# A chunk step's attention work in another order on TensorE, ScalarE and VectorE

## The chip, the cores and the metric

The kernel runs on one core of one Trainium2 chip. The metric is the device time of one execution in microseconds. Times of before and after are medians over several executions. A profile is one further execution, with its own time.

## What is computed

One layer of a language model tower over 4,096 tokens (two rows of 2,048): an embedding in two factors, attention, and a mixture of 48 experts. In attention the projections are laid out with the heads ahead of the positions, so by the letters of the einsum each token attends across its 16 heads: a score block is 16 by 16 for each token, and the softmax runs over 16.

```python
h = einsum('bsr,re->bse', A[x], B)                   # 64 -> 256 features
# attention, on layernorm(h)
Q, K, V = proj(Wq, bq), proj(Wk, bk), proj(Wv, bv)   # (n, 16 heads, s, 16)
attn = softmax(einsum('nqhd,nkhd->nhqk', Q, K) * scale)
h = h + einsum('nse,fe->nsf', einsum('nhql,nlhd->nqhd', attn, V), Wo) + bo
# experts, on layernorm(h): each of 48 takes its 128 best tokens
vals, idx = top_k((xf @ Wr.T).T, cap)
hh = gelu(einsum('ecd,esdm->ecsm', xf[idx], W1) + b1)
y = (einsum('ecsm,esmk->ecsk', hh, W2) + b2) * softmax(vals)
out = h + zeros.at[idx].add(y)
```

## The kernel before

The program gives every engine its own list of instructions, written out by hand, and orders the engines among each other by semaphores. There is no scheduler: what stands first in an engine's list runs first on it, and an instruction that waits holds all behind it on that engine.

The tokens are worked through in 8 chunks of 512. `embed_chunks` calls an engine's step function (`pe_step`, `act_step`, `dve_step`, `sp_step`) for c = 0 to 10. Step c holds the embedding of chunk c (while c < 8, the flag `front`), the projections to Q, K and V of chunk c - 1 (1 <= c <= 8, `proj`) and the attention of chunk c - 3 (c >= 3, `attend`; LAG is 3). So steps 3 to 7 hold all three, step 8 has no embedding, steps 9 and 10 have attention alone, and step 10 (`is_last`) also the first two output products of the next stage. After it come the output products with the second layer norm and the router, the choice of tokens, and the experts.

The parts of a step:

- Embedding: `rows_transpose` turns gathered rows (PE, L614), `rowsT_copy` copies them (DVE), `embed` multiplies with B (PE, L622), `h_copy` takes the result out of PSUM (ACT, L924); each for two halves j. `pair_stats` (DVE), `root` (ACT, L928, a square root, whose function table has to be loaded), `scale_rows` (DVE), `row_transpose` (PE, L628) and `xT_copy` (ACT, L933) make the normalised rows for the next step's projections.
- Projections: six halves n = 0 to 5, two each for Q, K and V. `proj_half(n)` is the product (PE, L655), `bias_half(n)` the copy with bias out of PSUM (ACT, L951 for n < 4, L955 in two pieces for n = 4, 5). There is one PSUM tile for them, `proj_ps`, so product n waits for copy n - 1. POOL stores each copy to DRAM.
- Attention, for two halves of 64 small products: `scores` (PE, L673) gives a half's scores; `less_max` (DVE, L1169 and L1172) takes the maximum and subtracts; `exponentials` (ACT, L962, again with a table load when another table was in use); `over_sums` (DVE, L1177, L1179, L1181) divides by the sums; `prob_transpose` (PE, L681); `prob_t_copy` (ACT, L971, two pieces); `value_product` (PE, L693); `attended` (DVE, L1186); `out_transpose` (PE, L702); `y_out`, called by `y_half` (ACT, L980).

SP loads K, Q and V of a later chunk from DRAM into the large tile `big`. The last K piece waits for a step's second scores, and Q and V stand behind it. L numbers are the lines of the kernel before; in the changed kernel lines behind the first edit are lower by one on ACT and DVE.

## Time and profile before

| | us |
|---|---|
| median of 3 runs | 637.01 (636.16 to 638.97) |
| profiled execution | 635.14 |
| its span in the trace | 633.3 |
| steps 3 to 7 in it | 122.57 |
| step 8 | 22.01 |
| step 9 | 21.81 |
| step 10 | 20.31 |

A step is counted from the start of its first scores (L673) in the chain of work to the start of the next step's (in the list of PE's instructions these scores start up to 0.08 us earlier, as the work ahead of them still drains). The steps follow each other at 59.40, 84.24, 108.19, 133.32, 157.68, 181.97, 203.98 and 225.79 us; what comes after step 10 starts at 246.10. The answers used below are: the page (busy time of each engine, and the chain of work that ended last), tables of busy time by stretch with the granted clock of TensorE, and the order of instructions in time on one engine, where brackets hold the idle time before an instruction and what ended it.

### The profile page before, as it was taken

The numbers are of one execution on the slowest core, as the hardware profiler recorded it, in microseconds if no ns is written. First come the engines' busy times: TensorE is split into PE (matmuls) and PEld (weight loads), VectorE is DVE, ScalarE is ACT, GpSimd is POOL, SyncE is SP. The second block draws the span as 40 slices with busy tenths as digits, with TensorE's granted clock in tenths as the row PEclk, the third lists the DMA queues.
The fourth block names the chain that finished last, engine by engine and source line by source line (L and its number), as shares of the span: only waits on it lengthen the run. The fifth ranks groups of instructions, "written<-read, shape, count | busy, mean of one in ns | idle before, by whom it ended". The sixth has DMA issues, their size and how long they took to land.

```text
span 633.3 us, 14853 instructions
## 1 busy us (share of the span) xinstructions
PE 518.2 (82%) x5314; PEld 426.4 (67%) x5314; DVE 309.4 (49%) x827; ACT 274.5 (43%) x628; POOL 235.6 (37%) x248
## 2 busy tenths in 40 slices
PE   2578898898898688998000799999999999999993
PEld 0324567576676576665000699999999999999992
DVE  6321654746633455778998334333433333343431
ACT  1333767767776244454100244443443444434441
POOL 7735442542311121333000434544444444435422
PEclk9965999999998899999655699999999999999997
DMA  3248846547546413676997169999999999983222
GB/s 101 52 143 235 189 116 186 159 118 193 156 122 163 93 55 116 216 231 194 347 387 266 53 201 281 302 281 283 288 283 288 284 296 288 290 232 51 42 27 25
DMA packets 115826, 120.85 MB, mean 191 GB/s; under 512 B 58688, under 2 KB 79040, under 8 KB 115776
## 3 DMA queue, kind: packets, MB, share of 16 engines
q1 hardware_dynamic: 100352, 90.25, 45.9%
q0 software_dynamic: 15424, 29.90, 19.6%
q8 instruction: 36, 0.59, 0.4%
q14 instruction: 14, 0.11, 0.1%
HBM read 88.66 MB, written 31.46 MB: 190 GB/s over the span
## 4 chain that ended last, share of the span: by engine, by line
PE 76%; DVE 12%; ACT 5%; issue 4%; DMA 1%; POOLq 0%; POOL 0%; DVEq 0%; ACTq 0%
PE att_ps L842 27%; PE att_ps L693 9%; PE proj_ps L855 7%; PE att_ps L673 7%; PE proj_ps L713 5%; PE proj_ps L655 4%; DVE y_t L1280 3%; PE bank L622 3%; PE bank L832 3%; ACT prob_t L971 2%; PE att_ps L779 2%; PE proj_ps L863 2%; PE bank L876 2%; ACT big L951 1%; PE att_ps L702 1%
## 5 line engine op out<-in xcount | busy, mean ns | idle before, releaser
L842 PE MATMUL att_ps<-work,big 128*128 128x128 f32 x1536 | 188.8, 277 | 0.0
L842 PEld LDWEIGHTS att_ps<-work,big 128*128 128x128 f32 x1536 | 182.6, 193 | 1.4 <-issue 0.2
L1093 ACT ACTIVATE work<-att_ps,y_t 128x128 f32<-128x128 f32 x384 | 109.4, 368 | 149.8 <-PE att_ps L842 149.8
L593 POOL DMA_INDIRECT out<-work,y_t x48 | 76.0, 1583 | 133.8 <-DVE work L1383 44.6
L579 POOL DMA_INDIRECT work<-xn_dram,y_t x48 | 47.5, 989 | 73.0 <-DVE y_t L1341 55.2
L1370 DVE TENSOR_SCALAR work<-proj_ps,y_t 128x128 f32<-128x128 f32 x96 | 29.3, 347 | 92.5 <-PE proj_ps L855 92.5
L511 POOL DMA_DIRECT2D qkv_dram<-big x48 | 26.9, 560 | 108.8 <-ACT big L951 54.9
L693 PE MATMUL att_ps<-big,prob_t 128*32 128x64 f32 x1024 | 53.8, 386 | 14.8 <-ACT prob_t L971 14.8
L693 PEld LDWEIGHTS att_ps<-big,prob_t 128*32 128x32 f32 x1024 | 47.7, 148 | 20.8 <-issue 11.2
L1378 DVE TENSOR_SCALAR work<-proj_ps,y_t 128x256 f32<-128x256 f32 x48 | 23.2, 484 | 62.7 <-PE proj_ps L863 46.4
L855 PE MATMUL proj_ps<-work,big 128*64 128x128 f32 x768 | 52.5, 279 | 0.0
L673 PE MATMUL att_ps<-big 128*32 128x64 f32 x1024 | 47.9, 372 | 0.0
L655 PE MATMUL proj_ps<-work 64*128 64x256 f32 x192 | 38.6, 483 | 10.4 <-ACT big L951 9.4
L673 PEld LDWEIGHTS att_ps<-big 128*32 128x32 f32 x1024 | 43.4, 179 | 2.3 <-issue 1.4
L855 PEld LDWEIGHTS proj_ps<-work,big 128*64 128x64 f32 x768 | 40.9, 136 | 5.8 <-issue 0.2
L538 POOL TENSOR_TENSOR work<-work,b_sb 128x512 f32<-128x512 f32 x16 | 21.4, 1341 | 62.2 <-DMA out<-work 27.7
L951 ACT ACTIVATE big<-proj_ps,bqkv_sb 128x512 f32<-128x512 f32 x32 | 36.5, 1139 | 12.3 <-PE proj_ps L655 11.6
L655 PEld LDWEIGHTS proj_ps<-work 64*128 64x128 f32 x192 | 16.3, 208 | 34.1 <-ACT big L951 17.0
L492 POOL DMA_INDIRECT rows_sb<-A,ids_sb x32 | 31.4, 980 | 9.9 <-issue 8.7
L1131 DVE BATCH_NORM_STATS2 bn<-work 128x6 f32<-128x256 f32 x64 | 27.1, 464 | 16.1 <-ACT work L924 15.6
L622 PE MATMUL bank<-b_sb,work 128*128 128x512 f32 x32 | 23.0, 808 | 7.5 <-DVE work L1126 7.5
L1169 DVE TENSOR_REDUCE row_max<-att_ps 128x32 f32<-128x512 f32 x16 | 11.3, 703 | 36.5 <-PE att_ps L673 36.5
(155 smaller groups left out, 669.6 us busy)
## 6 DMA issues: line engine op xcount, KB each, us to landing
big<-W SPq DMA_DIRECT2D x48, 1024.0 KB, 6.2
qkv_dram<-big POOLq DMA_DIRECT2D x48, 256.0 KB, 3.0
big<-qkv_dram SPq DMA_DIRECT2D x192, 64.0 KB, 3.1
big<-W SPq DMA_DIRECT2D x48, 256.0 KB, 7.8
work<-h_dram SPq DMA_DIRECT2D x16, 256.0 KB, 3.0
out<-work SPq DMA_DIRECT2D x16, 256.0 KB, 3.0
xn_dram<-work SPq DMA_DIRECT2D x16, 256.0 KB, 2.2
h_dram<-work POOLq DMA_DIRECT2D x28, 128.0 KB, 3.3
```

Source lines behind the costliest of these rows:

```text
L492: pool.indirect_dma_start(out=rows_sb[:, k, :], out_offset=None, in_=A, in_offset=bass.IndirectOffsetOnAxis(ap=ids_sb[:, col:col + 1], axis=0)
L579: pool.indirect_dma_start(out=xg[:, e % 4, :], out_offset=None, in_=xn_dram, in_offset=bass.IndirectOffsetOnAxis(ap=tok_idx[:, e:e + 1], a ...
L593: pool.indirect_dma_start(out=out, out_offset=bass.IndirectOffsetOnAxis(ap=rows, axis=0), in_=y_sb[:, e % 4, :], in_offset=None, compute_o ...
L622: pe.matmul(bank[0][:, :], rowsT[:, :], b_sb[:, :], start=True, stop=True).then_inc(s_h, 1)
L655: last = pe.matmul(proj_ps[:, k, 0:E], bw_sb[r, n * P:(n + 1) * P], xaT[r, cp, :, :].rearrange("p j t -> p (j t)"), start=True, stop=True)
L673: last = pe.matmul(att_ps[32 * q:32 * q + 32, 2 * cp + half, at:at + 4 * H], q_op[:, :, g], k_bd[cp][:, :, g], start=True, stop=True)
L693: last = pe.matmul(att_ps[32 * q:32 * q + 32, 2 * cp + half, at:at + 4 * D], prob_t[:, half, be, 2 * q + a, :, :].rearrange("p b h -> p (b ...
L713: last = pe.matmul(bank[2 + k][:, n * E:(n + 1) * E], att_sb[k][:, h, n, :], wo_sb[:, h, :], start=(h == 0), stop=(h == NH2 - 1))
L842: last = pe.matmul(h_bank[2 * k + half][:, q * P:(q + 1) * P], w1[:, h, ss, mh * P:(mh + 1) * P], xgT[:, k, h * P:(h + 1) * P], start=(h = ...
L855: last = pe.matmul(bank[2 + k][KO * v:KO * v + KO, h * P:(h + 1) * P], w2[:, ss, mh, :], act[:, k, MH * ss + mh, :], start=(mh == 0), stop ...
L951: sc.activation(to.rearrange("p (a t) -> p a t", a=2), proj_ps[:, :, 0:E], ACT.Identity, bias=bqkv_sb[:, n:n + 1]).then_inc(s_qkv_sb, 1)
L1093: last = sc.activation(act[:, k, n, :], h_bank[2 * k + half][:, q * P:(q + 1) * P], ACT.Gelu, bias=b1_sb[:, bass.ds(e * SUB * MH + n, 1)])
```

## The change

Only the order of calls in the three step functions changes; no instruction is added or taken away by the text.

- PE: the first half's probability transposes move from behind projection half 2 to directly behind the second half's scores. The first value product then stands behind projection half 1. Projection halves 2 and 3 stand together behind the second half's transposes. Half 4 moves behind the second value product and the first output transposes, half 5 to the very end.
- ACT: the copy of the first transposes follows the first exponential, ahead of the second `h_copy`; bias copy 2 moves behind the second half's exponential and copy; the root stands ahead of bias copy 3; the output copies stand ahead of bias copies 4 and 5.
- DVE: the first half's sums and division move ahead of the second `rowsT_copy` and the second half's maximum.

```diff
 pe_step:
+                if attend:
+                    prob_transpose(c - LAG, 1 - cp, 0)
                 if front:
                     embed(c, 1)
                 proj_half(1)
-                proj_half(2)
-                if attend:
-                    prob_transpose(c - LAG, 1 - cp, 0)
-                proj_half(3)
                 if attend:
                     value_product(c - LAG, 1 - cp, 0)
                     prob_transpose(c - LAG, 1 - cp, 1)
-                proj_half(4)
+                proj_half(2)
+                proj_half(3)
                 if attend:
                     value_product(c - LAG, 1 - cp, 1)
-                if attend:
                     out_transpose(c - LAG, 1 - cp, 0)
+                proj_half(4)
                 if front:
                     row_transpose(c)
-                proj_half(5)
                 if attend:
                     out_transpose(c - LAG, 1 - cp, 1)
+                proj_half(5)
 act_step:
                 if attend:
                     exponentials(c - LAG, 0)
+                if attend:
+                    prob_t_copy(c - LAG, 1 - cp, 0)
                 if front:
                     h_copy(c, 1)
                 bias_half(1)
-                bias_half(2)
                 if attend:
                     exponentials(c - LAG, 1)
-                    prob_t_copy(c - LAG, 1 - cp, 0)
-                bias_half(3)
-                if attend:
                     prob_t_copy(c - LAG, 1 - cp, 1)
+                bias_half(2)
                 if front:
                     root(c)
+                bias_half(3)
                 if is_last(c):
                     root2(0, 0)
+                y_half(0)
                 bias_half(4)
-                y_half(0)
                 if front:
                     xT_copy(c, cp)
+                y_half(1)
                 bias_half(5)
-                y_half(1)
 dve_step:
                     pair_stats(c, 0)
+                if attend:
+                    over_sums(c - LAG, 0)
+                if front:
                     rowsT_copy(c, 1)
                 if attend:
                     less_max(c - LAG, 1 - cp, 1)
-                    over_sums(c - LAG, 0)
```

On PE, in a full step, from the second half's scores to the step's last product. "x32" and so on count the instructions in a row; a projection half is "x2". Before:

```order
 L673 MATMUL att_ps<-big 32x64 x32
 L622 MATMUL bank<-b_sb,work 128x512
 L655 MATMUL proj_ps<-work 128x256 x4
 L681 MATMUL att_ps<-ident,prob_xn 128x128 x4
 L655 MATMUL proj_ps<-work 128x256 x2
 L693 MATMUL att_ps<-big,prob_t 32x64 x32
 L681 MATMUL att_ps<-ident,prob_xn 128x128 x4
 L655 MATMUL proj_ps<-work 128x256 x2
 L693 MATMUL att_ps<-big,prob_t 32x64 x32
 L702 MATMUL att_ps<-ident,prob_xn 128x128 x4
```

And now, in the same place:

```order
 L673 MATMUL att_ps<-big 32x64 x32
 L681 MATMUL att_ps<-ident,prob_xn 128x128 x4
 L622 MATMUL bank<-b_sb,work 128x512
 L655 MATMUL proj_ps<-work 128x256 x2
 L693 MATMUL att_ps<-big,prob_t 32x64 x32
 L681 MATMUL att_ps<-ident,prob_xn 128x128 x4
 L655 MATMUL proj_ps<-work 128x256 x4
 L693 MATMUL att_ps<-big,prob_t 32x64 x32
 L702 MATMUL att_ps<-ident,prob_xn 128x128 x4
 L655 MATMUL proj_ps<-work 128x256 x2
```

The transposes (L681) stand ahead of the embedding product, two projection halves stand between the second transposes and the second value product, and one more has gone behind it.

On ACT, in a full step, from the first bias copy to the root. L951 is a bias copy, L962 an exponential, L971 the copy of the transposed probabilities, L924 the copy of h. Before:

```order
L951 ACTIVATE big<-proj_ps,bqkv_sb 128x512
L962 ACT_TABLE_LOAD
L962 ACTIVATE prob_xn<-prob_xn 128x512
L924 ACTIVATE work<-bank 128x512
L951 ACTIVATE big<-proj_ps,bqkv_sb 128x512 x2
L962 ACTIVATE prob_xn<-prob_xn 128x512
L971 ACTIVATE prob_t<-att_ps 64x32x16 x2
L951 ACTIVATE big<-proj_ps,bqkv_sb 128x512
L971 ACTIVATE prob_t<-att_ps 64x32x16 x2
L928 ACT_TABLE_LOAD
```

And now (each line number lower by one):

```order
L950 ACTIVATE big<-proj_ps,bqkv_sb 128x512
L961 ACT_TABLE_LOAD
L961 ACTIVATE prob_xn<-prob_xn 128x512
L970 ACTIVATE prob_t<-att_ps 64x32x16 x2
L923 ACTIVATE work<-bank 128x512
L950 ACTIVATE big<-proj_ps,bqkv_sb 128x512
L961 ACTIVATE prob_xn<-prob_xn 128x512
L970 ACTIVATE prob_t<-att_ps 64x32x16 x2
L950 ACTIVATE big<-proj_ps,bqkv_sb 128x512
L927 ACT_TABLE_LOAD
```

What is ahead of the first exponential stays, with its table load. The second exponential has the first half's copy ahead of it, and one bias copy fewer.

## Rows read from the trace of the kernel before

**Rows 1.** The page: busy time of each engine; shares of the chain that ended last.

```profile
PE 518.2 (82%) x5314; PEld 426.4 (67%) x5314; DVE 309.4 (49%) x827; ACT 274.5 (43%) x628; POOL 235.6 (37%) x248
...
PE 76%; DVE 12%; ACT 5%; issue 4%; DMA 1%; POOLq 0%; POOL 0%; DVEq 0%; ACTq 0%
```

**Rows 2.** Busy time by stretch: length, engines, granted clock, DMA share, GB/s.

```profile
59.40:181.97 122.57, 109.03 (x1524) 79.85 (x1525) 69.62 (x130) 86.13 (x110) 45.96 (x66) 0.99 0.61 161
181.97:203.98 22.01, 18.91 (x300) 14.69 (x303) 8.01 (x12) 15.18 (x19) 3.23 (x6) 0.92 0.51 141
203.98:225.79 21.81, 15.66 (x276) 13.55 (x277) 7.75 (x12) 6.57 (x10) 4.78 (x4) 0.92 0.44 101
```

**Rows 3.** PE in order of time, step 6: start, duration, work [idle before].

```profile
133.25 3.04 PE L673 MATMUL att_ps<-big 128*32 128x64 f32 x64
...
138.36 3.01 PE L673 MATMUL att_ps<-big 128*32 128x64 f32 x64
141.30 1.12 PE L622 MATMUL bank<-b_sb,work 128*128 128x512 f32 x2
...
143.85 0.70 PE L655 MATMUL proj_ps<-work 64*128 64x256 f32 x4 [0.79 <-ACT big L951]
144.62 0.66 PE L681 MATMUL att_ps<-ident,prob_xn 128*128 128x128 f32 x4
...
147.03 3.50 PE L693 MATMUL att_ps<-big,prob_t 128*32 128x64 f32 x64 [0.99 <-ACT prob_t L971]
...
152.40 3.15 PE L693 MATMUL att_ps<-big,prob_t 128*32 128x64 f32 x64 [0.65 <-ACT prob_t L971]
...
157.61 3.05 PE L673 MATMUL att_ps<-big 128*32 128x64 f32 x64
```

**Rows 4.** ACT in order of time, the same step.

```profile
138.03 1.10 ACT L951 ACTIVATE big<-proj_ps,bqkv_sb 128x512 f32<-128x512 f32 x1
139.15 1.28 ACT L962 ACT_TABLE_LOAD   x1
140.44 1.00 ACT L962 ACTIVATE prob_xn<-prob_xn 128x512 f32<-128x512 f32 x1
...
145.18 0.62 ACT L962 ACTIVATE prob_xn<-prob_xn 128x512 f32<-128x512 f32 x1
145.70 1.18 ACT L971 ACTIVATE prob_t<-att_ps 64x512 f32<-64x512 f32 x2
...
156.17 1.05 ACT L980 ACTIVATE y_t<-att_ps 128x512 f32<-128x512 f32 x1 [1.25 <-PE att_ps L702]
157.02 0.43 ACT L933 ACTIVATE work<-bank 128x256 f32<-128x256 f32 x1
157.33 1.14 ACT L955 ACTIVATE big<-proj_ps,bqkv_sb 128x256 f32<-128x256 f32 x2
```

**Rows 5.** DVE in order of time, the same step.

```profile
142.78 0.68 DVE L1177 TENSOR_REDUCE row_sum<-prob_xn 128x32 f32<-128x512 f32 x1
...
143.88 0.69 DVE L1181 TENSOR_TENSOR prob_xn<-prob_xn,row_sum 128x512 f32<-128x512 f32 x1
...
146.94 3.20 DVE L1181 TENSOR_TENSOR prob_xn<-prob_xn,row_sum 128x512 f32<-128x512 f32 x1
```

**Rows 6.** L951: all 24 (min/median/max ns); six beside first value products; those products.

```profile
L951 ACT ACTIVATE big<-proj_ps,bqkv_sb x24: 687/894/3694, 64.4 to 193.7; 128x512 f32<-128x512 f32 x24
...
193.60:196.00 2.40, 2.22 (x1) 0.50 0.68 166
sum 17.05, ACT 15.88; mean ACT 2.65
...
sum 17.40, PE 16.83 PEld 15.07; mean PE 3.37 PEld 3.01
```

**Rows 7.** PE in order of time, step 9.

```profile
212.96 0.93 PE L681 MATMUL att_ps<-ident,prob_xn 128*128 128x128 f32 x4 [3.25 <-DVE prob_xn L1181]
215.27 3.84 PE L693 MATMUL att_ps<-big,prob_t 128*32 128x64 f32 x64 [1.38 <-ACT prob_t L971]
```

## The prediction

> **What bounds the kernel now.** I read the page first. TensorE is busy 82% of the span, and the chain that ended last lies on it for 76% [rows 1]. The change touches only the eleven chunk steps at the start, so I cut that part into steps: the five full ones (steps 3 to 7: embedding, projection and attention together) take 122.57 us, 24.51 us each; then come step 8 (no embedding, 22.01), step 9 (attention alone, 21.81) and step 10 (attention and two output products) [rows 2]. PE is busy 109.03 of those 122.57 us: 21.8 us of work and 2.7 us of idle time in each full step. Nothing behind the steps can absorb a delay, since what follows waits for the last chunk. So a step costs what PE works plus what it waits.
>
> I take the step that starts at 133.32 as the template and give all times as offsets from the start of its first scores. Its waits are three: 0.79 for a bias copy of ACT, 0.99 before the first value product and 0.65 before the second, both for ACT's copy of the transposed probabilities [rows 3]. These 2.43 us are all that "other work while ACT copies" can win per step.
>
> **The change, part by part (steps 3 to 7).**
>
> *The first half's transposes straight behind the second half's scores.* The second scores start at 5.04 and end at 8.0 [rows 3]. The transposes need the first half normalised. ACT's first exponential ends at 8.12: it stands behind a copy of h, a bias copy of 1.10 and a table load of 1.28, and the change moves none of these [rows 4]. Three DVE operations follow, from 142.78 to 144.57, 1.79 us [rows 5]. Today they begin 1.34 us after the exponential's end, behind the second half's maximum and subtraction; the change takes them ahead of these, so they can end at 8.12 + 0.05 + 1.79 = 9.96. PE stands from 8.0 to 10.0: a new wait of 2.0 us. Before, the second embedding product (1.06) and two projection halves filled that time [rows 3]. The transposes end at 10.6, the embedding product at 11.7 (its input copy on DVE, now behind the normalisation, is done by then), one projection half at 12.3.
>
> *First value product.* ACT copies the transposes in 1.18 us [rows 4], 10.65 to 11.85, under the embedding product: the 0.99 wait is gone. The product starts at 12.35 instead of 13.7. The five of today average 3.37 us [rows 6]; that of the template is 3.50 [rows 3]. It ends at 15.7.
>
> *The second half's softmax.* Its scores were ready at 8.0, but on DVE its maximum now stands behind the first half's sums, and on ACT its exponential stands behind that half's copy, the second copy of h and bias copy 1. The bias copy starts at 12.5, together with the value product. Its price is the doubtful term. Today a bias copy starts at the very start of this product in six steps and takes 2.65 us on average, where the shortest of all 24 such copies takes 0.69 and the longest, one of the six, 3.69 [rows 6]; in the template DVE's multiply, also started there, takes 3.20 instead of 0.69 [rows 5]. Bounds: 0.69 and 3.69; I take 2.65, since its rows are of the same copy beside the same product. So it ends at 15.15, the exponential (0.62 [rows 4]) at 15.8, the three DVE operations at 17.65. PE idles from 15.7 to 17.7, a wait of 2.0 which has no counterpart today: there the transposes follow the value product at once. At the bounds the transposes start at 16.4 (copy 0.69, exponential 1.00 as beside the scores [rows 4], and DVE 0.4 slower for the same reason) and at 18.5 (copy held for 3.69).
>
> *Second value product.* Transposes to 18.3, ACT's copy to 19.55. One projection half runs beside it to 18.95. The next needs bias copy 2, which stands behind ACT's copy: 19.55 + 0.7 = 20.3, a wait of 1.37, and ends at 21.0. Here the "other work" is itself waiting for ACT. The 0.65 wait is gone, the product runs 21.05 to 24.4, with the same 3.37.
>
> *The end of the step.* Today the next step's scores start 2.1 us after the second value product's end (155.55 to 157.61 [rows 3]). Now a projection half is moved here, and the last one needs bias copy 4, which stands behind the output copy: transposes 0.6, output copy 0.85 (156.17 to 157.02), bias copy pair 1.14, last half 0.63, row transpose 0.2 [rows 4], in sum 3.4. The next scores start at 27.8. Against 24.51 that is +3.3 a step, +16.5 over five. As idle time: 2.0 + 2.0 + 1.4 + 0.4 + 0.1 against 2.7, the same +3.2. With the bounds: +1.9 a step (+9.5) and +4.5 (+22.5).
>
> *Moved at no cost.* POOL stores each chunk's projections as bias copies come; the last one ends 1.5 us into the next step, as late as today's by 0.7, and its loads by SP feed a step later. SP's loads of K, Q and V go by the second scores, whose offset is unchanged. The root's table load (1.28) now stands before bias copy 3; it is covered by the second value product, and would cost its 1.28 if that cover were gone. In steps 1 and 2, without attention, the reorder moves one short root past one copy, with nothing on PE's path that is worth a term.
>
> **Steps 8 to 10.** Step 8 has the same chain without the embedding product: scores end at 6.6, transposes wait until 8.8, value product at 10.7, bias copy (2.22 there today) to 13.0, transposes at 15.5, second value product at 18.8, next scores at 25.3 against 22.0: +3.3 (+1.9 and +4.1 at the bounds). Step 9 has nothing but attention. PE waits 3.25 us for the first normalisation [rows 7], and there DVE's new order gives back the 1.34 us that the first sums now stand behind: -1.3; the second half's chain fits under the value product. In step 10 the two output products fill that wait, so nothing is won, and the exponential now runs beside the value product: between 0 and +1, I take +0.2.
>
> **Sum.** 16.5 + 3.3 - 1.3 + 0.2 = +18.7 us. The profiled execution took 635.14 us (span 633.3), so 653.8; the median of the three runs is 637.01, 1.9 above it. I forecast 654.5. Bounds on the profiled execution: 9.5 + 1.9 - 1.3 = +10, hence 645; 22.5 + 4.1 - 1.3 + 1 = +26, hence 662.
>
> **Rivals.**
> 1. *The order as above, but no slowing beside the value product.* The bias copy takes its 0.69 us and the second transposes wait 0.7 us instead of 2.0. +10 us, 646. For it: the same copies take 0.69 when no product starts beside them. Against it: the six that did average 2.65 [rows 6].
> The Trainium skill (SBUF — State Buffer, section on the two separate sides) has PE, ACT and the VectorE's own port pair never waiting for each other, and DMA unable to slow an engine. By that rule this rival is the outcome; the traced 3.69 us copy speaks against the rule here.
> 2. *The clock falls too.* In step 8 of today, after 4 us of thin work behind the second scores, the granted clock of the value product is 0.50 (1.2 GHz) [rows 6]; in step 9 the transposes take 0.93 instead of 0.66 us and the product 3.84 [rows 7]. The new gaps come at that very place in every full step. Price: 0.27 + 0.47 us for these two, up to 1.7 for an embedding product (1.06) and a projection half (0.66) that take double: about 2.2 a step, +11 on top of 18.7, 665. Against it: today's full steps have three waits between those two products' ends as well, and their mean clock is 0.99 [rows 2].
> The Trainium skill (TensorE: Matmul & The Clock Gate, on how oscillation bites) has gaps of idle time put the clock to half; the row of step 8 agrees.
> 3. *Faster.* All three ACT waits are covered and nothing new appears: 5 x 2.43 + 1.3 = 13.4 us less, 622. It takes the first half normalised by offset 8.0 and bias copy 2 done before the second transposes. It decides at a sum of waits under 2.7 us a step; the first wait alone is 2.0 by today's rows, as the exponential ends at 8.12.
> 4. *No change.* The first exponential is 2 us earlier (ACT not late with its table load), and no slowing: 27.8 - 2.0 - 1.3 = 24.5, within a microsecond or two of today, about 637. The queue ahead of the exponential is unmoved, so little speaks for it.
>
> **How the numbers follow.** Forecast (648 to 662) 0.60; rival 1 0.17; rival 2 0.13; rival 3 0.04; rival 4 0.06. From 644 to 667 all of the first three lie, with the unknown copy's bounds; what is left out is 0.10 of rivals 3 and 4 and the upper tail of rival 2. 0.5% is 3.2 us, about what a measurement of this kernel can tell from no change. Slower 0.90, same 0.06, faster 0.04.
>
> **What would show it.** Right: full steps of 27 to 28.5 us; PE's transposes behind the second scores wait some 2 us for DVE's multiply; the second ones again; a projection half waits over 1 us for the bias copy; the waits for the probability copy gone; a bias copy of 2 to 3.7 us beside the first value product; step 9 shorter by 1.3. Wrong: an exponential ending before 7 us, a bias copy of 0.7 us there, steps below 26 us, or a clock under 1.00 in the full steps.

## The result, and the profile after

| | before | after |
|---|---|---|
| median | 637.43 us (4 runs) | 664.82 us (4 runs, 664.04 to 665.58) |
| ratio | | 1.0439, 95% interval 1.0415 to 1.0463 |
| profiled execution, its span | 635.14, 633.3 us | 664.04, 662.2 us |
| PE busy in the full steps | 109.03 of 122.57 us | 116.03 of 145.42 us |
| a full step (mean of five) | 24.51 us | 29.08 us |
| step 8 | 22.01 us | 26.89 us |
| step 9 | 21.81 us | 21.26 us |
| start of step 10 to the first transposes of the next stage | 22.01 us | 23.94 us |

The changed kernel is slower by 27 us, 4.4%. The forecast was 18.7 us slower, 654.5. The direction holds. The time lies above the range of 648 to 662 that the forecast gave a chance of 0.60, and inside the wider range of 644 to 667 only because that range took in rival 2. The size does not hold. The page of the changed kernel, busy time and chain, answers to [rows 1]:

```profile
PE 526.7 (80%) x5314; PEld 429.8 (65%) x5314; DVE 307.4 (46%) x827; ACT 283.7 (43%) x628; POOL 234.7 (35%) x248
...
PE 67%; DVE 15%; ACT 9%; issue 6%; DMA 1%; POOL 0%; POOLq 0%; DVEq 0%; ACTq 0%
```

The chain that ended last has moved from PE (76% to 67%) to DVE (12 to 15), ACT (5 to 9) and the time between a release and a start (4 to 6). The same stretches as in [rows 2], in the changed kernel (length, busy time of PE, PE's weight loads, DVE, ACT and POOL, granted clock, DMA share, GB/s):

```profile
59.83:205.25 145.42, 116.03 (x1523) 82.52 (x1526) 66.27 (x130) 91.71 (x110) 45.48 (x66) 0.87 0.49 131
205.25:232.14 26.89, 20.71 (x300) 15.75 (x303) 7.93 (x12) 16.13 (x18) 3.26 (x7) 0.87 0.42 119
232.14:253.40 21.26, 15.18 (x277) 13.27 (x279) 8.37 (x12) 7.52 (x10) 3.99 (x4) 0.84 0.53 131
```

The five full steps grew by 22.85 us. 15.85 of them are idle time of PE (29.39 against 13.54), and 7.0 are PE's busy time, which grew from 109.03 to 116.03 with the same instructions: the granted clock of the stretch is 0.87 instead of 0.99. Step 8 adds 4.88, step 9 gives back 0.55, and step 10 with the start of the next stage adds 1.93.

PE in one full step of the changed kernel, in order of time, which answers to [rows 3] (start, duration, work, and in brackets the idle time before it with what ended it):

```profile
122.61 3.01 PE L673 MATMUL att_ps<-big 128*32 128x64 f32 x64
127.60 0.66 PE L681 MATMUL att_ps<-ident,prob_xn 128*128 128x128 f32 x4 [1.98 <-DVE prob_xn L1180]
128.10 1.51 PE L622 MATMUL bank<-b_sb,work 128*128 128x512 f32 x2
129.54 1.23 PE L655 MATMUL proj_ps<-work 64*128 64x256 f32 x4
130.69 3.67 PE L693 MATMUL att_ps<-big,prob_t 128*32 128x64 f32 x64
136.57 0.66 PE L681 MATMUL att_ps<-ident,prob_xn 128*128 128x128 f32 x4 [2.20 <-DVE prob_xn L1180]
...
139.22 1.23 PE L655 MATMUL proj_ps<-work 64*128 64x256 f32 x4 [1.36 <-ACT big L950]
140.38 3.12 PE L693 MATMUL att_ps<-big,prob_t 128*32 128x64 f32 x64
```

There are three waits, at the places and nearly of the sizes that were forecast: 1.98, 2.20 and 1.36 us. The two waits for ACT's probability copy, 0.99 and 0.65 us in [rows 3], are gone, as the change meant. What was not in the sum is the length of the work between: in this step the embedding product takes 1.51 us instead of 1.12 (1.02 to 1.92 in the five), and two of the projection halves 1.23 instead of 0.70. The small products are not longer: those of L693 were busy for 33.90 us in the five steps, 33.76 before. ACT beside the first value product, which answers to [rows 4]:

```profile
130.81 3.10 ACT L950 ACTIVATE big<-proj_ps,bqkv_sb 128x512 f32<-128x512 f32 x1 [0.57 <-PE proj_ps L655]
133.44 1.24 ACT L961 ACTIVATE prob_xn<-prob_xn 128x512 f32<-128x512 f32 x1
```

The bias copy is slowed, and so is the exponential behind it: 1.24 instead of 0.62 us.

### The profile page after: what moved, and what is told of

Read it like the earlier page. It is cut to its first block, busy times and chain, and to the rows that moved or that the text cites. A ratio compares the mean times of both kernels' runs of the same rounds, so it can differ in the third digit from the quotient of the medians.

```text
span 662.2 us, 14853 instructions
## 1 busy us (share of the span) xinstructions
PE 526.7 (80%) x5314; PEld 429.8 (65%) x5314; DVE 307.4 (46%) x827; ACT 283.7 (43%) x628; POOL 234.7 (35%) x248
## 3 DMA queue, kind: packets, MB, share of 16 engines
q0 software_dynamic: 15424, 29.90, 18.7%
## 4 chain that ended last, share of the span: by engine, by line
PE 67%; DVE 15%; ACT 9%; issue 6%; DMA 1%; POOL 0%; POOLq 0%; DVEq 0%; ACTq 0%
PE att_ps L841 26%; PE proj_ps L854 7%; PE proj_ps L655 5%; PE proj_ps L713 5%; PE att_ps L693 4%; PE att_ps L673 4%; DVE y_t L1281 3%; PE bank L622 3%; PE bank L831 3%; ACT big L950 2%; ACT prob_xn L961 2%; PE att_ps L778 2%; DVE row_sum L1176 2%; PE att_ps L681 2%; DVE prob_xn L1180 2%
## 5 line engine op out<-in xcount | busy, mean ns | idle before, releaser
L693 PE MATMUL att_ps<-big,prob_t 128*32 128x64 f32 x1024 | 54.5, 391 | 5.5 <-ACT prob_t L970 5.5
L693 PEld LDWEIGHTS att_ps<-big,prob_t 128*32 128x32 f32 x1024 | 48.3, 158 | 13.6 <-issue 10.5
L655 PE MATMUL proj_ps<-work 64*128 64x256 f32 x192 | 43.7, 541 | 15.5 <-ACT big L950 12.8
L1379 DVE TENSOR_SCALAR work<-proj_ps,y_t 128x256 f32<-128x256 f32 x48 | 23.2, 484 | 62.8 <-PE proj_ps L862 48.9
L950 ACT ACTIVATE big<-proj_ps,bqkv_sb 128x512 f32<-128x512 f32 x32 | 43.4, 1355 | 11.5 <-PE proj_ps L655 11.0
L673 PE MATMUL att_ps<-big 128*32 128x64 f32 x1024 | 47.9, 372 | 0.0
L655 PEld LDWEIGHTS proj_ps<-work 64*128 64x128 f32 x192 | 18.3, 234 | 41.8 <-ACT big L950 19.1
L673 PEld LDWEIGHTS att_ps<-big 128*32 128x32 f32 x1024 | 43.4, 179 | 2.5 <-issue 1.4
L538 POOL TENSOR_TENSOR work<-work,b_sb 128x512 f32<-128x512 f32 x16 | 21.1, 1317 | 63.4 <-DMA out<-work 27.8
L1130 DVE BATCH_NORM_STATS2 bn<-work 128x6 f32<-128x256 f32 x64 | 30.1, 512 | 26.1 <-ACT work L923 25.5
L970 ACT ACTIVATE prob_t<-att_ps 64x512 f32<-64x512 f32 x32 | 18.9, 592 | 45.0 <-PE att_ps L681 44.8
L681 PE MATMUL att_ps<-ident,prob_xn 128*128 128x128 f32 x64 | 11.3, 302 | 28.6 <-DVE prob_xn L1180 28.6
```

The costliest lines, as they stand in the source:

```text
L655: last = pe.matmul(proj_ps[:, k, 0:E], bw_sb[r, n * P:(n + 1) * P], xaT[r, cp, :, :].rearrange("p j t -> p (j t)"), start=True, stop=True)
L673: last = pe.matmul(att_ps[32 * q:32 * q + 32, 2 * cp + half, at:at + 4 * H], q_op[:, :, g], k_bd[cp][:, :, g], start=True, stop=True)
L693: last = pe.matmul(att_ps[32 * q:32 * q + 32, 2 * cp + half, at:at + 4 * D], prob_t[:, half, be, 2 * q + a, :, :].rearrange("p b h -> p (b ...
L950: sc.activation(to.rearrange("p (a t) -> p a t", a=2), proj_ps[:, :, 0:E], ACT.Identity, bias=bqkv_sb[:, n:n + 1]).then_inc(s_qkv_sb, 1)
L1130: dve.bn_stats(bn6[:, n, :], src[:, n, :]).then_inc(m_bn, 1)
```

## The experiments

The medians above are of several runs. Each kernel below has one execution, unless an interval stands beside it, and executions of the kernel before ranged from 634.06 to 640.04 us, so a whole differing by 3 us says little. The mean length of the five full steps, read from the first scores of step 3 to those of step 8 in each trace, is the sharper measure.

**1. The second exponential ahead of the slowed copy.**

```diff
                     prob_t_copy(c - LAG, 1 - cp, 0)
+                    exponentials(c - LAG, 1)
                 if front:
                     h_copy(c, 1)
                 bias_half(1)
                 if attend:
-                    exponentials(c - LAG, 1)
                     prob_t_copy(c - LAG, 1 - cp, 1)
```

> The changed kernel with one move on ACT: the second half's exponential stands ahead of the second copy of h and bias copy 1, so that it runs before the first value product starts. Theory A (the new time is the order's chain: the second half's softmax is held behind the bias copy that is slowed beside the value product): the wait of PE before the second transposes falls from about 2.2 us to under 0.5 in each full step, a full step from 29.1 to about 27 us, the whole by 10 to 13 us to about 653. Theory B (what was missed is TensorE's clock, which falls after thin stretches whatever ACT does): the waits go as A says, but products at half speed stay, step about 27.3. Rival C (the second transposes wait for DVE and its load, not for the exponential's place): no change, step 29.

Measured: 661.76 us, a full step of 28.61. The exponential did go ahead (0.63 us, done before the product), and yet the second transposes still waited 1.56 us (1.00 to 2.61 in the five steps). DVE in that step:

```profile
130.02 2.53 DVE L1130 BATCH_NORM_STATS2 bn<-work 128x6 f32<-128x256 f32 x2 [1.73 <-ACT work L923]
...
132.76 0.91 DVE L1176 TENSOR_REDUCE row_sum<-prob_xn 128x32 f32<-128x512 f32 x1
```

The two statistics of the embedding, 0.75 us elsewhere, take 2.53 beside the value product, and the second half's sums stand behind them. A expected a step of 27. It named the right stretch, but one engine too few: ACT's order was only a part of the link.

**2. The same, and on DVE the sums ahead of the statistics.**

```diff
-                if front:
-                    pair_stats(c, 1)
                 if attend:
                     over_sums(c - LAG, 1)
+                if front:
+                    pair_stats(c, 1)
```

> The run with the second exponential ahead on ACT, and on DVE the second half's sums ahead of the second pair's statistics too, so that nothing of the second softmax stands behind work that is slowed beside the value product. Theory A: the DVE sums start beside the value product about 1.3 us after it and at worst take 1.8 us more, so the wait before the second transposes is under 0.5 us instead of 1.56 to 2.2; a step of 27 to 27.5, the whole about 655. Rival (the sums are themselves held to the product's end, as the multiply was in the kernel before): the wait stays over 1 us and the step at 28.3 or more.

Measured: 654.75 us, a full step of 26.97, 2.1 us less than the change's. PE's second transposes follow the product at once:

```profile
128.08 3.10 PE L693 MATMUL att_ps<-big,prob_t 128*32 128x64 f32 x64
131.11 0.66 PE L681 MATMUL att_ps<-ident,prob_xn 128*128 128x128 f32 x4
```

It is the same in all five steps. The second wait is thus shown to come from work placed ahead of the second softmax on both engines, which is slowed beside the product. PE's busy time in the five steps did not fall with it (115.72 us, clock 0.90; in the change 116.03 and 0.87).

**3. Idle transposes in the waits.**

```diff
+            def fill():
+                for _ in range(11):
+                    pe.transpose(bank[1][:, 3 * P:4 * P], ident[:, :], ident[:, :])
                 if attend:
+                    fill()
                     prob_transpose(c - LAG, 1 - cp, 0)
...
                     value_product(c - LAG, 1 - cp, 0)
+                    fill()
                     prob_transpose(c - LAG, 1 - cp, 1)
```

> The changed kernel with 11 idle transposes of the identity into unused columns of a PSUM bank ahead of the first and of the second probability transposes (about 1.6 us of work in each of the two waits of 2.0 and 2.2 us, so it should fit inside them). Theory A (waits alone): no change, 664 within 2 us, since the waits end when they did. Theory B (the clock falls because of the gaps, and costs 1.2 to 1.5 us a full step): granted clock 1.00 in the full steps instead of 0.88 and 0.82, the embedding product back from 1.35 to 1.06 us and projection halves from 1.2 to 0.66, a step of 27.7, the whole 6 to 8 us less, about 657.

Measured: 655.48 us, a full step of 27.76, granted clock of the stretch 0.96. PE in a step:

```profile
150.97 1.43 PE L719 MATMUL bank<-ident 128*128 128x128 f32 x11
153.12 0.66 PE L681 MATMUL att_ps<-ident,prob_xn 128*128 128x128 f32 x4 [0.72 <-DVE prob_xn L1186]
153.61 1.02 PE L622 MATMUL bank<-b_sb,work 128*128 128x512 f32 x2
154.56 0.70 PE L655 MATMUL proj_ps<-work 64*128 64x256 f32 x4
```

The transposes start when they did (what was wait is now filler and 0.72 us of wait), and the work behind runs at full speed again. Work that computes nothing made the kernel 9 us faster in this one execution; 6.6 of it (5 x 1.32) are in the full steps. This is the clock's price, and B's number. In busy time: 122.36 us in the five steps, less 5 x 2.85 us of filler, is 108.1, the 109.03 of [rows 2] within 1 us.

**4. Both together.**

> The run before it with the 11 idle transposes in each of the two waits added. If clock and chain are two separate causes, their gains add: 1.3 us a step for the clock and 1.5 for the chain, a step of 26 to 26.4, the whole 646 to 649; the idle transposes before the second probability transposes may cost up to 1 us a step where no wait is left. If they are one cause (the clock falls because of the second wait alone), the fill brings nothing more than the move: 655.

The edits are those of 2 and 3. Measured: 657.27 us, a full step of 26.73, clock 0.99. The expected 26 to 26.4 was missed, and the gains don't add: 0.24 us a step on top of experiment 2 instead of 1.3. Without the fillers (14.2 us) PE was busy for 107.0 us in the five steps, 8.7 less than in experiment 2, so the clock's part is won, 1.7 us a step. But where the second wait is gone the second filler (1.42 us) stands on the path itself and costs most of that. So the causes are separate, while this remedy for the one pays only where there is a wait to fill.

**5. The loads taken away from the value product.**

```diff
                 sp.wait_ge(s_qkv_st[cp][1], 16 * (c // 2 + 1))
+                wait_from_first(sp, s_pv, 2 * (c - 1) + 1)
                 for u in range(8):
```

> The changed kernel, with SP's loads of Q and V held until the first value product of the step is done, so that little DMA traffic runs beside that product. Theory C1 (ACT's copy beside the value product is slow because of PE's reads and the loads together): bias copy 1 falls from about 2.6 us to 1.0 to 1.4, the full step by 1 to 1.5 us, the whole to about 658. Theory C2 (PE's reads alone slow it): bias copy 1 stays at 2.2 us or more, the whole stays at 664. In either case the product itself may shorten from 3.5 to 3.1 us if the loads delay it.

Measured: 664.8 us, a full step of 29.07. Busy time beside the first value product of two steps (length, PE, weight loads, DVE, ACT, POOL, clock, DMA share, GB/s), in which ACT does the copy of h and the bias copy, or the bias copy and the exponential:

```profile
159.90:162.40 2.50, 2.50 (x50) 2.30 (x50) 0.05 (x1) 2.48 (x3) 0.00 (x0) 1.00 0.00 0
190.35:193.00 2.65, 2.65 (x55) 2.65 (x59) 1.68 (x4) 2.65 (x2) 0.00 (x0) 0.82 0.03 6
```

And the same places in the changed kernel, with the loads where they were:

```profile
158.70:161.25 2.55, 2.55 (x50) 2.36 (x50) 0.01 (x1) 2.53 (x3) 0.00 (x0) 1.00 0.60 123
189.30:191.90 2.60, 2.60 (x54) 2.60 (x58) 1.30 (x4) 2.58 (x2) 0.00 (x0) 0.88 0.40 87
```

The DMA share is 0.00 and 0.03 instead of 0.60 and 0.40, and the copies are as slow as before: the copy of h takes 2.39 us in the first (2.48 in the change), the bias copy 2.60 in the second (2.62). POOL does nothing there either. C1 falls, C2 holds: the loads have no visible part in it.

**6. The value product on neighbouring columns, after the change.** The product reads another 64 columns of the same tile, so the attention's values are not the reference's.

```diff
-                                             v_bd[cp][:, :, 32 * a + 4 * (4 * half + be) + q], start=True, stop=True)
+                                             v_bd[cp][:, 32 * a + 4 * (4 * half + be) + q, :], start=True, stop=True)
```

> The changed kernel, but the value product reads 64 neighbouring columns of V's tile instead of 64 columns that lie 256 bytes apart; the attention's values are therefore not the reference's, the amount of work is the same. The choice of tokens sees other data, so only the steps' times count, not the whole. Theory D1 (the wide steps of PE's reads are what slows ACT and DVE beside them): bias copy 1 at 0.7 to 0.9 us, the exponential behind it at 0.62 instead of 1.24, full steps of 27 us. Theory D2 (any reads of PE do it): bias copy 1 still 2.2 us or more, steps of 29.

Measured: a full step of 25.39. PE, then ACT and DVE beside it:

```profile
123.82 1.10 PE L693 MATMUL att_ps<-big,prob_t 128*32 128x64 f32 x64
```

```profile
124.15 0.68 ACT L950 ACTIVATE big<-proj_ps,bqkv_sb 128x512 f32<-128x512 f32 x1
124.72 0.63 ACT L961 ACTIVATE prob_xn<-prob_xn 128x512 f32<-128x512 f32 x1
```

```profile
124.28 0.75 DVE L1130 BATCH_NORM_STATS2 bn<-work 128x6 f32<-128x256 f32 x2 [1.07 <-ACT work L923]
```

The product takes 1.10 us instead of 3.1 to 3.7, and neither ACT nor DVE is slowed. D1 holds. Some ACT and DVE work now runs behind the short product rather than beside it, but the bias copy lies wholly beside it (124.15 to 124.83, the product ends at 124.92), and the statistics overlap it for 0.6 us. The product itself in the five steps, first in the changed kernel, then here (length, PE, weight loads, clock, DMA share, GB/s):

```profile
59.83:205.25 145.42, 33.90 (x640) 29.95 (x640) 0.87 0.49 131
60.35:187.28 126.93, 15.60 (x640) 13.69 (x640) 0.84 0.58 152
```

That is 3.66 us less a step, which is the whole gain of 3.69. Where the clock was 0.50 the short product took 1.93 us, where it was 1.00 it took 1.10. The second transposes still wait 1.49 to 2.36 us here, since the product that the second softmax ran beside is shorter too. So this run shows what slows ACT and DVE; it does not say that a step would gain if the slowing alone went.

**7. The same edit in the kernel before.**

> The kernel before, its value product reading 64 neighbouring columns of V's tile instead of columns 256 bytes apart; the attention's values are not the reference's, and only the times of the steps count. The product should take 1.1 us instead of 3.4 and DVE's multiply and ACT's bias copy beside it 0.69 instead of 2.7: if both go to the path, a full step is 24.5 - 4.5 = 20.0 us; if the waits for ACT take back what the shorter product gives (it covers the bias copies and sums today), 21 to 22.

The first product of a step, and what ACT and DVE do beside it:

```profile
93.56 1.10 PE L693 MATMUL att_ps<-big,prob_t 128*32 128x64 f32 x64 [0.99 <-ACT prob_t L971]
```

```profile
93.44 0.69 ACT L951 ACTIVATE big<-proj_ps,bqkv_sb 128x512 f32<-128x512 f32 x1
93.47 0.69 DVE L1181 TENSOR_TENSOR prob_xn<-prob_xn,row_sum 128x512 f32<-128x512 f32 x1
```

The order is that of the kernel before, and the bias copy and the multiply start 0.1 us ahead of the product as they did there. They take 0.69 us each, instead of 3.16 and 3.20 in the step of [rows 4] and [rows 5], which confirms D1 with no instruction moved.

Measured: a full step of 21.22 us against 24.51; one of the five, of 22.9, has a 1.25 us gap in the second product that nothing in the trace releases. The waits of 0.79, 0.99 and 0.65 us stay as in [rows 3], and a new one of 0.67 appears before the turn of the normalised rows, for DVE. The second guess holds: PE's busy time falls by 4.1 us a step (the product alone by 4.5, from 33.76 to 11.25 over five steps), and 0.8 of that comes back as idle time. In the kernel before, too, the way V is read costs more than all waits of a step together: 3.3 us in each full step.

**8. The first transposes one place later.**

```diff
-                if attend:
-                    prob_transpose(c - LAG, 1 - cp, 0)
                 if front:
                     embed(c, 1)
                 proj_half(1)
+                if attend:
+                    prob_transpose(c - LAG, 1 - cp, 0)
+                proj_half(2)
                 if attend:
                     value_product(c - LAG, 1 - cp, 0)
                     prob_transpose(c - LAG, 1 - cp, 1)
-                proj_half(2)
                 proj_half(3)
 act_step:
                     exponentials(c - LAG, 0)
-                if attend:
-                    prob_t_copy(c - LAG, 1 - cp, 0)
                 if front:
                     h_copy(c, 1)
                 bias_half(1)
                 if attend:
+                    prob_t_copy(c - LAG, 1 - cp, 0)
                     exponentials(c - LAG, 1)
+                bias_half(2)
+                if attend:
                     prob_t_copy(c - LAG, 1 - cp, 1)
-                bias_half(2)
```

> The changed kernel's idea with the first transposes one place later: on PE they stand behind the second embedding product and projection half 1, with half 2 between them and the value product, half 3 behind the second transposes; ACT and DVE follow (copy of h, bias copy 1, copy of the transposes, second exponential, bias copy 2). Theory A (the first wait comes from asking for the normalisation 2 us too early): the wait before the first transposes falls from 2.0 us to about 0.3 and the clock stays at 1.00 up to there, while the second exponential still falls beside the value product and leaves a wait of 1.5 to 2.5 us before the second transposes; a full step of 25.6 to 26.5, the whole 645 to 650. Rival (the place of the transposes does not matter, any order with the first sums ahead costs as much): step 28 to 29, the whole 660.

Measured: 654.91 us, a full step of 27.47. The expectation missed. The transposes' wait is gone, but a wait as long stands one instruction ahead of them, and the second transposes still wait 0.68 to 1.43 us:

```profile
124.24 2.08 PE L622 MATMUL bank<-b_sb,work 128*128 128x512 f32 x2 [2.23 <-DVE work L1125]
...
127.41 0.70 PE L681 MATMUL att_ps<-ident,prob_xn 128*128 128x128 f32 x4
```

The embedding product waits 2.23 us (2.16 to 2.24 in the five steps) for DVE's copy of the turned rows (L1125), and that copy stands behind the first half's sums, which wait for ACT's exponential. In the change itself this link is hidden, because the transposes ahead of the product wait for the same sums. That this copy is the link is theory F of the next two runs.

**9. That copy put back ahead of the sums.**

```diff
                     pair_stats(c, 0)
+                    rowsT_copy(c, 1)
                 if attend:
                     over_sums(c - LAG, 0)
-                if front:
-                    rowsT_copy(c, 1)
```

> The run with the transposes one place later, with DVE's second copy of the turned rows put back ahead of the first sums. Theory F: the embedding product waits no more (2.2 us a step gone), the transposes wait about 0.3, the clock stays at 1.00; the second exponential is still slowed beside the value product and leaves 1 to 1.5 us of wait; a full step of 24.8 to 25.6 instead of 27.5, the whole 640 to 645. Rival (another link holds the first half, the table load or the copy of h): the wait appears elsewhere and the step stays above 26.5.

Measured: 645.76 us, a full step of 25.61, 1.86 less than in 8. The embedding product waits no more, the first transposes 0.24 to 0.38 us. The second ones wait 1.05 to 1.84:

```profile
121.42 0.66 PE L681 MATMUL att_ps<-ident,prob_xn 128*128 128x128 f32 x4 [0.38 <-DVE prob_xn L1180]
123.46 3.82 PE L693 MATMUL att_ps<-big,prob_t 128*32 128x64 f32 x64 [0.74 <-ACT prob_t L970]
129.12 0.66 PE L681 MATMUL att_ps<-ident,prob_xn 128*128 128x128 f32 x4 [1.84 <-DVE prob_xn L1180]
```

F holds, though step and whole end just above the 25.6 and 645 that it allowed, and the clock was 0.95, not 1.00: of the first wait, nearly all is gone once neither the transposes nor the embedding product ask for DVE's sums too early.

**10. The DVE part alone, in the kernel before.**

> The kernel before with the change's DVE part alone: the first half's sums ahead of the second copy of the turned rows and of the second maximum. The run with the transposes one place later showed PE's second embedding product waiting 2.2 us for that copy, which stands behind the sums. Theory F (that copy is the link): the embedding product waits 2.2 us in each of the five full steps, the step 26.5 to 27, the whole 646 to 652, although no transposes were moved. By my forecast's step (the copy is done in time behind the sums, and the first wait belongs to the transposes' new place) nothing waits in the full steps and step 9 is 1.3 us shorter: 635 to 637.

The edit is the DVE part of the change. Measured: 653.77 us, a full step of 28.17.

```profile
98.16 1.12 PE L622 MATMUL bank<-b_sb,work 128*128 128x512 f32 x2 [2.16 <-DVE work L1126]
101.04 1.23 PE L655 MATMUL proj_ps<-work 64*128 64x256 f32 x4 [0.78 <-ACT big L951]
```

F holds, and the forecast's step for this order, that nothing waits, does not. One call moved on DVE, with PE's and ACT's orders untouched, costs 3.66 us a step. Of the 18.3 us over the five steps 8.4 are idle time of PE (21.93 against 13.54), and 9.9 are busy time (118.92 against 109.03), of which 8.2 are in projection halves, embedding products and probability transposes: part of them ran at half speed (1.23 for a projection half), with a clock of 0.89 over the stretch. That second part is why the step is longer than the 26.5 to 27 expected.

**11. PE's and ACT's parts alone.** The changed kernel with DVE as before.

> The changed kernel with DVE as in the kernel before: PE's and ACT's parts alone. The first transposes then wait for sums that stand behind the second maximum: 3.3 us instead of 2.0, while the second maximum is done 1.8 us earlier, which helps no one, since ACT's exponential waits behind the first copy. Expected: a full step of 30 to 30.5, the whole 670 to 673. Rival (the DVE part is what costs, as it holds the copy of the turned rows): a step of 27 and the whole near 652.

Measured: 676.03 us, a full step of 30.57. The first transposes wait 3.25 us, as expected; the whole is 3 us above the expected 670 to 673, with a clock of 0.81 over the five steps. The rival falls. In the change as a whole the DVE part is worth 1.5 us a step, because the transposes stand where they do. The parts don't add: each is a loss alone (+3.7 and +6.1), together +4.6.

**12. Two small moves in the kernel before.**

```diff
                 bias_half(1)
-                bias_half(2)
                 if attend:
                     exponentials(c - LAG, 1)
+                bias_half(2)
+                if attend:
                     prob_t_copy(c - LAG, 1 - cp, 0)
 dve_step:
                 if attend:
+                    if not proj:
+                        over_sums(c - LAG, 0)
                     less_max(c - LAG, 1 - cp, 1)
-                    over_sums(c - LAG, 0)
+                    if proj:
+                        over_sums(c - LAG, 0)
```

> The kernel before with two small moves: on ACT the second exponential goes ahead of bias copy 2, so that the copy of the first transposes starts 0.55 us earlier; on DVE the first sums go ahead of the second maximum only in the steps without projections (9 and 10). From the kernel before's rows: the wait of 0.99 us before the first value product falls to about 0.45 in six steps, -3 us, and step 9 is 1.3 us shorter; together about -4 us, 633 against 637. If the wait is bound by something else (the transposes themselves), only the 1.3 us of step 9 show. If bias copy 2 then comes too late for projection half 3, no change.

Measured over 12 executions of it and 17 of the kernel before: 635.85 us against 637.27, ratio 0.998, interval 0.996 to 0.9999. The gain is 1.4 us where 4 were expected. The wait before the first value product is 0.61 us instead of 0.99 in four of the full steps, where 0.45 was expected; a full step takes 24.20 us instead of 24.51, and step 9 took 20.96 instead of 21.81. Step 9 gives less than the 1.3 expected, as its first copy of probabilities now stands behind the second exponential:

```profile
211.55 0.66 PE L681 MATMUL att_ps<-ident,prob_xn 128*128 128x128 f32 x4 [1.98 <-DVE prob_xn L1182]
214.71 3.46 PE L693 MATMUL att_ps<-big,prob_t 128*32 128x64 f32 x64 [2.50 <-ACT prob_t L971]
```

It has the lowest time of the orders that compute the reference, by 0.2%, which is at the edge of what these runs can tell from no change.

## Why the forecast was right in its direction and short in its size

**The bound.** Right. A step is PE's work plus PE's waits, and the chain after the change still has PE for 67%. Of the 29 us that the steps added in the profiled executions, the later stages took up 0.6 at most.

**The three waits.** Right, their causes included. Forecast 2.0, 2.0 and 1.4 us with 0.4 at the end; measured in the five full steps 1.96 to 2.09, 1.51 to 2.50 (mean 2.08), 1.24 to 1.42, and 0.30 for the last projection half. PE's idle time is 5.88 us a step (29.39 over five) against 5.9 forecast. Two waits of ACT's copy went, as forecast.

**The copy beside the value product.** Right on the mechanism, loose on the parts. It was priced at 2.65 us and the exponential behind it at 0.62. Measured, up to the next start on ACT, the copy held 1.1 to 2.6 us and the exponential up to 1.3; from the copy's start to the exponential's end it was 2.2 to 3.9 us, where 3.3 was forecast. In one step (at 158.72) the copy of h ahead of it was the slowed one, at 2.48. Experiments 1 and 2 add what the forecast's list of queued work lacked: DVE's statistics stand ahead of the second sums, and are slowed as well.

**The step that failed: the term of 21.8 us of PE's work a step.** The sum took each duration of PE from the trace before, and left the clock to rival 2, at a chance of 0.13 and a price of 2.2 us a step. The work took 23.2 us: 7.0 us more over the five steps, 1.4 a step, of which 4.2 are in the projection halves (25.31 against 21.08) and 1.7 in the embedding products (13.29 against 11.59). Experiment 3 puts 1.32 us a step on it and brings the step to 27.76, where the forecast without the clock had 27.8. Thus the forecast's likeliest case had the waits and rival 2 had the clock: 3.17 us of idle time and 1.40 of slower work make the 4.57 measured. The forecast's own signs say the same: it named a clock under 1.00 in the full steps as a sign of being wrong, and it was 0.87; it named steps of 27 to 28.5 as right, and they took 29.08. The 665 us of rival 2 against 664.82 measured is partly luck, since its 2.2 us a step was too dear by 0.9, and steps 8 to 10 were priced too low. The argument against it, that today's steps have waits as well and a clock of 0.99, compared the number of waits, not their lengths: the longest wait of the full step in [rows 3] is 0.99 us, those after the change are 2.0 and 2.2. One such wait is enough for most of the price: experiment 2 has only the first of them and PE busy for 115.72 us, and experiment 10 has one of 2.2 us (beside the 0.8 that was there before) and 118.92.
The Trainium skill (TensorE: Matmul & The Clock Gate, on how oscillation bites) has idle gaps that recur in each turn of a loop bring the half clock in each turn. Experiment 3 agrees: with most of each of these gaps filled, and nothing else changed, the clock over the five steps was 0.96 instead of 0.87.

**Steps 8 to 10.** Step 8: forecast +3.3, measured +4.88, of which PE's busy time is 1.80 (20.71 against 18.91); with the gaps filled the step took 25.62, where 25.3 was forecast. Step 9: forecast -1.3, measured -0.55. The first wait fell from 3.25 to 2.02, but the second exponential, now beside the value product, took 2.22 us and left a new wait of 1.15; "the second half's chain fits under the value product" was wrong. Its sign "step 9 shorter by 1.3" did not show. Step 10: forecast +0.2, with an upper bound of +1; measured +1.9. The same wait, 1.03 us, arises there, and the first output transposes run at half speed (four in 1.06 us instead of 0.66).

**A slip in the upper bound.** The forecast has the second transposes start at 18.5 at that bound, 0.8 us later than its 17.7; that makes +4.1 a step, not +4.5, and the sum's upper end about 660 instead of 662. (With the copy's 3.69 us its own steps give 18.7 and +4.3.) The measured time is above either.

**Rival 1 and the page behind it.** Rival 1, without the slowing, had 646; the copy beside the product was slowed in every full step, so it falls. The Trainium skill (SBUF — State Buffer, section on the two separate sides) has PE, ACT and VectorE's own ports never waiting on each other, and DMA apart from them. For the second half the trace agrees: with a DMA share of 0.00 the copies are just as slow as with 0.60. The first half does not hold here: the bias copy took 3.10 us beside a product with the wide step, and 0.68 beside one with neighbouring columns.

**Rivals 3 and 4.** Neither showed. The exponential ended at 8.15 us after the step's start (125.71 less 117.56), as the forecast had it, 8.12.

**Left open.** Why DVE and ACT are held for 1.1 us in one step and 2.6 in the next beside the same product was not settled; the DMA traffic is ruled out, the place in the product at which they start is not. The scores (L673), which read K with the same step of 256 bytes, take 3.0 us as well; but beside them a bias copy took 1.10 us instead of 0.69, an exponential 1.00 instead of 0.62 and the statistics 1.13 instead of 0.75 (step 6 of the kernel before), a much milder slowing. What makes the difference was not tested. That a gap of a certain length lowers the clock was not measured; only that filling these gaps undoes it.

## What to carry to other kernels

When work is pulled forward on one engine, look at what its producer has queued behind the same condition: in experiments 8 and 10 one call moved on DVE held back a small copy that PE needed, 2.2 us in each step. And price a new wait twice, for its length and for the work behind it, because TensorE may run that at half speed (1.4 us a step here). Before waits are shuffled, ask why the product that they surround takes its time: reading V with a wide step cost 3.3 us a step, more than all of the waits that the change meant to remove. What another layout of V would cost elsewhere was not measured.

## What the runs showed of the hardware that was not expected

- 64 small products that read 64 neighbouring columns each take 1.10 us at the full clock and 1.93 at half; on 64 columns 256 bytes apart they take 3.1 to 3.8 us (3.33 in step 8 of the kernel before, at a mean clock of 0.65).
- Beside the products with the wide step, work of ACT and DVE that touches SBUF can take several times as long (a bias copy up to 3.69 us instead of 0.69, the multiply up to 3.65 instead of 0.69, the statistics 2.53 instead of 0.75, an exponential 2.22 instead of 0.62), even with no DMA traffic; beside products on neighbouring columns the copy, the multiply and the statistics took 0.69, 0.69 and 0.75.
- Filling waits with 22 transposes a step that compute nothing made a kernel faster (29.08 to 27.76 us a step).
